# Weights of a two-step graph network: turned by DMA transposes in place of TensorE

### What is the reference?

```python
S = S + eye(n); R = S / clip(S.sum(axis=1), 1e-12)
Xf, Xa = h, h                                  # h = relu(layernorm(x))
for s in range(2):
    logits = (Xa @ W1) @ W2 @ (Xa @ W3).T
    A = softmax(top_p(logits, 0.9))
    Xf, Xa = R @ Xf, A @ Xa
    Z = Z + Xf @ U1s[s] + Xa @ U2s[s]
out = x + layernorm(h + Z) * gamma + beta
```

### Which lines change?

A block of weights is split while it still lies in rows in SBUF. ScalarE writes the f16 high part of a chunk over rows that are no longer needed, GpSimd writes the low part (f32 minus high) over the f32 chunk itself, so the high part of the next chunk waits for the low part of this one. Then the sync engine issues a DMA transpose of both parts (128 x 1024 f16) into the ring slot; chunk 0 takes two transposes. The turning, the product with minus the identity and their PSUM tiles are gone. adj is loaded in 7 pieces, each after the R chunk that lay there has landed. The reciprocal of adj's row sums goes from VectorE to GpSimd (an integer guess and four Newton steps), `take_logits` goes into the middle of the search, and the ring of R parts in step 1 goes from 4 slots to 3.

```diff
+        def parts_of(c):
+            s, kind, n, q = block_at(c)
+            k = 2 if kind == "R" else n % len(E[s])
+            rows = (E0, E1, AD)[k]
+            a, w = q * CHUNK, len(blocks[q]) * P
+            halfs = rows[:, :].bitcast(f16)
+            hi = halfs[:, 2 * a - w:2 * a] if q else first_hi[s][n % 2 if s else k]
+            return rows[:, a:a + w], hi, halfs[:, 2 * a:2 * a + w]
...
+            def turn(c):
+                slot, m = c % RING, len(blocks[c % NG])
+                sp.wait_ge(parted, c + 1)
+                if c >= RING:
+                    sp.wait_ge(used, c - RING + 1)
...
+                    both = rows[:, :].bitcast(f16)[:, 2 * a - w:2 * a + w]
+                    sp.dma_start_transpose(ring[slot][:, 0:2 * m, :], both).then_inc(landed[slot], 16)
...
+            def lo_part(c):
+                whole, hi, lo = parts_of(c)
+                pool.wait_ge(hi_made, c + 1)
+                nc.gpsimd.tensor_tensor(lo, whole, hi, ALU.subtract).then_inc(parted, 1)
...
+            def adj_recip_of(n):
+                pool.wait_ge(adj_summed, 2 * (n + 1))
...
+                for k in range(4):
+                    nc.gpsimd.tensor_scalar(tmp_r, col["row_scale"], col["row_sum"], 2.0, ALU.mult, ALU.subtract)
+                    pool.drain()
+                    last = nc.gpsimd.tensor_scalar(col["row_scale"], tmp_r, col["row_scale"], -1.0, ALU.mult, ALU.mult)
...
+            for n in range(T - 1):
+                for q in range(NG):
+                    lo_part(first_of("R", n) + q)
+                    if q == 5 and n >= 1:
+                        lo_of_Xa(n - 1)
+                if n >= 1:
+                    make_parts(T + n - 1, OWN)
+                for q in range(NG):
+                    lo_part(first_of("A", n) + q)
+                    if q == 4:
+                        lo_of_Xf(n)
                         add_eye(n + 1)
...
+                adj_recip_of(n + 1)
...
-            for p in range(T + 1):
-                if p + 1 < T:
-                    keep(p + 1)
-                if p >= 1:
-                    finish(p - 1)
+            for p in range(T + 2):
+                if p < T:
+                    if p >= 1:
+                        keep(p)
+                    for q in range(NG):
+                        lo_part(C0 + p * NG + q)
+                if p >= 2:
+                    finish(p - 2)
...
             def hi_part(c):
                 s, kind, n, q = block_at(c)
...
-                nc.scalar.activation(ring[slot][:, 0:m, 0:P], pT[c % 2][:, 0:m, :], ACT.Copy).then_inc(hi_made, 1)
-
-            def lo_part(c):
...
-                nc.scalar.activation(ring[slot][:, 0:m, P:2 * P], pT[c % 2][:, 0:m, :], ACT.Copy).then_inc(lo_left, 1)
...
+                if q > 0:
+                    act.wait_ge(parted, c)
+                whole, hi, _ = parts_of(c)
+                nc.scalar.activation(hi, whole, ACT.Copy).then_inc(hi_made, 1)
...
-            def turn(c):
...
-                    last = nc.tensor.matmul(pT[c % 2][:, b % GB, :], src[:, b * P:(b + 1) * P], ident[:, :],
-                                            is_transpose=True, start=(b % GB == 0), stop=False, skip_group_check=True)
...
-            def take_hi(c):
...
-                nc.tensor.matmul(pT[c % 2][:, 0:m, :], minus_eye[:, :], ring[c % RING][:, 0:m, 0:P],
-                                 start=False, stop=True, skip_group_check=True).then_inc(hi_taken, 1)
```

More of the change, by code:

```diff
@@ L105, in build_top_p_gnn @@
         U2 = sb("U2", [P, DC, D], f32)
-        RT = [U1[:, k, :].bitcast(f16).rearrange("p (b c) -> p b c", c=2 * P) for k in range(RING)]
+        RT = [U1[:, k, :].bitcast(f16).rearrange("p (b c) -> p b c", c=P) for k in range(RING_R)]
         E0, E1 = sb("E0", [P, NP], f32), sb("E1", [P, NP], f32)
@@ L113, in build_top_p_gnn @@
         choice = masked[:, :].bitcast(bf16)
-        unread = sb("unread", [P, N], u8)
-        ring = [sb(f"ring{i}", [P, GB, 2 * P], f16) for i in range(RING)]
+        unread = sb("unread", [P, 3328], u8)
+        first_hi = ([unread[:, k * 2 * CHUNK:(k + 1) * 2 * CHUNK].bitcast(f16) for k in range(3)],
+                    [U1[:, RING_R, k * CHUNK // 2:(k + 1) * CHUNK // 2].bitcast(f16) for k in range(2)])
+        ring = [sb(f"ring{i}", [P, 2 * GB, P], f16) for i in range(RING)]
         XN = [sb(f"XN{i}", [P, D], f32) for i in range(2)]
@@ L154, in build_top_p_gnn @@
         var_y, root_y, tmp_y, seed_y = [more_cols[:, 16 + k:17 + k] for k in range(4)]
-        side, factor = [more_cols[:, 20 + k:21 + k] for k in range(2)]
+        side, factor, seed_r, tmp_r = [more_cols[:, k:k + 1] for k in (20, 21, 27, 28)]
         middle = [more_cols[:, 22 + k:23 + k] for k in range(LEVELS)]
@@ L172, in build_top_p_gnn @@
         q_in = [sem("q_in0"), sem("q_in1")]
-        z_in, adj_in, rt_in = sem("z_in"), sem("adj_in"), [sem(f"rt_in{i}") for i in range(RING)]
+        z_in, adj_in, rt_in = sem("z_in"), sem("adj_in"), [sem(f"rt_in{i}") for i in range(RING_R)]
         ident_made, consts_made = sem("ident_made"), sem("consts_made")
@@ L181, in build_top_p_gnn @@
         t_moved, checked = sem("t_moved"), sem("checked")
-        turned, hi_made, hi_taken = sem("turned"), sem("hi_made"), sem("hi_taken")
-        lo_left, used = sem("lo_left"), sem("used")
+        hi_made, parted, used = sem("hi_made"), sem("parted"), sem("used")
+        landed = [sem(f"landed{i}") for i in range(RING)]
         RT_used = sem("RT_used")
@@ L203, in x_number, with landed_by, wait_landed, adj_parts @@
             return place[kind, n] if s == 0 else NB + 2 * n + (kind == "A")
+        def parts_of(c):
[6 more added lines that the diff above has]
+            return rows[:, a:a + w], hi, halfs[:, 2 * a:2 * a + w]
+        def landed_by(slot, c):
+            return 16 * sum(2 if d % NG == 0 else 1 for d in range(slot, c + 1, RING))
+        def wait_landed(eng, c):
+            for slot in range(RING):
+                eng.wait_ge(landed[slot], landed_by(slot, c))
+        def adj_parts(n):
+            return 1 + NG * n if n < T - 1 else 1 + NG * (n - 1) + NG * (len(TAIL_PARTS) + 1)
         x_chunks = (range(0, 4), range(4, 14), range(14, T - 1))
@@ L259, in load_z, with load_adj @@
                 sp.dma_start(zt[:, :], h_plus_z[n, :, :]).then_inc(z_in, 16)
-            def load_adj(n):
-                sp.wait_ge(turned, last_of("R", n - 1) + 1)
+            def load_adj(n, q):
+                a, b = q * CHUNK, min(N, (q + 1) * CHUNK)
                 if n == T - 1:
-                    for a, b in TAIL_PARTS:
-                        sp.dma_start(AD[a:b, 0:N], adj[full + a:full + b, :]).then_inc(adj_in, 16)
-                else:
-                    sp.dma_start(AD[:, 0:N], adj[n * P:(n + 1) * P, :]).then_inc(adj_in, 16)
+                    for lo, hi in TAIL_PARTS:
+                        sp.dma_start(AD[lo:hi, a:b], adj[full + lo:full + hi, a:b]).then_inc(adj_in, 16)
+                    sp.dma_start(AD[TAIL:P, a:b], adj[0:P - TAIL, a:b]).then_inc(adj_in, 16)
+                else:
+                    sp.dma_start(AD[:, a:b], adj[n * P:(n + 1) * P, a:b]).then_inc(adj_in, 16)
@@ new lines, in turn @@
+            def turn(c):
[3 more added lines that the diff above has]
+                    sp.wait_ge(used, c - RING + 1)
+                stored = stores_before(c, slot)
+                if stored:
+                    sp.wait_ge(slot_stored[slot], 16 * stored)
+                _, hi, lo = parts_of(c)
+                if c % NG:
+                    s, kind, n, q = block_at(c)
+                    a, w = q * CHUNK, m * P
+                    rows = AD if kind == "R" else E[s][n % len(E[s])]
+                    both = rows[:, :].bitcast(f16)[:, 2 * a - w:2 * a + w]
+                    sp.dma_start_transpose(ring[slot][:, 0:2 * m, :], both).then_inc(landed[slot], 16)
+                else:
+                    sp.dma_start_transpose(ring[slot][:, 0:m, :], hi).then_inc(landed[slot], 16)
+                    sp.dma_start_transpose(ring[slot][:, m:2 * m, :], lo).then_inc(landed[slot], 16)
@@ L293, in _ @@
             load_z(0, 0)
[L295 to L310, removed]
-                        store_rt(n, q)
[L312 to L316, removed]
+            for c in range(C0 + 16):
+                for kind, n in order0:
+                    q = c - first_of(kind, n) - 2
+                    if kind == "R" and 0 <= q < NG - 1:
+                        store_rt(n, q)
+                        if q > 0 and n + 1 < T:
+                            load_adj(n + 1, q - 1)
+                        if q == NG - 2:
+                            store_rt(n, q + 1)
+                            if n + 1 < T:
+                                load_adj(n + 1, q)
+                                load_adj(n + 1, q + 1)
+                if c < C0:
+                    turn(c)
+                if c == RING:
+                    load_q(0, 2)
+                for kind, n in order0:
```

(212 more changed lines are left out.)

126 lines of the change are left out of this document (39 added, 87 removed).

### Where does the old version spend its time?

The page is one execution under the profiler, slowest core; times in us unless marked ns, Lnnn a source line. Parts: engine busy times, 40 slices in busy tenths (PEclk is TensorE's granted clock), DMA queues, the critical chain, the costliest instruction groups (busy, mean ns, idle before and its releaser), DMA issues. The chain is left out here.

```text
span 3347.1 us, 43375 instructions
## 1 busy us (share of the span) xinstructions
PE 2895.2 (86%) x13650; PEld 1474.1 (44%) x13650; DVE 2507.8 (75%) x5234; ACT 2088.3 (62%) x3231; POOL 1033.3 (31%) x865
## 2 busy tenths in 40 slices
PE   4559995799999999999976467999999999999997
PEld 3424552355555555555532233444444444444443
DVE  4386768767676767676735888888888888888882
ACT  4434442344454545444426566999999999999961
POOL 3401211121111111121200005555546464646464
PEclk7679997899999999999988788999999999999999
DMA  5311211121222212121205011222222222222222
GB/s 187 98 44 64 98 61 47 54 98 64 83 79 73 89 67 94 64 98 64 95 30 175 22 47 58 81 92 82 91 82 89 91 82 92 91 92 80 91 86 73
DMA packets 150853, 271.38 MB, mean 81 GB/s; under 512 B 28940, under 2 KB 48908, under 8 KB 147209
## 3 DMA queue, kind: packets, MB, share of 16 engines
q1 hardware_dynamic: 150536, 267.89, 24.3%
HBM read 188.60 MB, written 79.23 MB: 80 GB/s over the span
## 5 line engine op out<-in xcount | busy, mean ns | idle before, releaser
L589 ACT ACTIVATE ring<-pT 128x512 f16<-128x512 f32 (+1 forms) x546 | 307.6, 563 | 761.2 <-PE pT L1121 760.2
L763 DVE SCALAR_TENSOR_TENSOR masked<-E,cols 128x3327 bf16<-128x3327 f32 x166 | 615.8, 3710 | 22.2 <-POOL E L444 8.0
L1135 PE MATMUL pA<-XA,ring 128*128 128x512 f16 x1352 | 517.2, 383 | 61.7 <-ACT XN L606 61.7
L1136 PE MATMUL pA<-XA,ring 128*128 128x512 f16 x1352 | 516.7, 382 | 0.0
L1137 PE MATMUL pA<-XA,ring 128*128 128x512 f16 x1352 | 516.4, 382 | 0.0
L1111 PE MATMUL pL<-K,qs 128*128 128x512 bf16 (+1 forms) x1092 | 266.0, 379 | 157.1 <-DVE E L752 125.6
L1072 PE MATMUL pZ<-U,xT 128*128 128x512 f32 x832 | 375.9, 595 | 3.5 <-DMA U<-in_L_gnn_U_dram 2.9
L431 POOL TENSOR_TENSOR xah<-XN,xah 128x512 f16<-128x512 f32 x26 | 98.0, 3768 | 840.7 <-ACT XN L606 840.7
L595 ACT ACTIVATE ring<-pT 128x512 f16<-128x512 f32 (+1 forms) x546 | 309.4, 567 | 0.0
L444 POOL TENSOR_TENSOR E<-masked,E 128x512 f32<-128x512 bf16 (+1 forms) x126 | 133.2, 1093 | 515.8 <-DVEq L1031 515.8
L1121 PE MATMUL pT<-ident,E 128*128 128x128 f32 x1144 | 179.5, 277 | 125.2 <-DVE cols L997 54.1
(11 more groups left out here) (197 smaller groups left out, 5534.5 us busy)
## 6 DMA issues: line engine op xcount, KB each, us to landing
U<-in_L_gnn_U_dram SPq DMA_DIRECT2D x54, 1024.0 KB, 5.2
AD<-in_adj_dram SPq DMA_DIRECT2D x25, 1663.5 KB, 7.3
rt_dram<-ring SPq DMA_DIRECT2D x156, 256.0 KB, 2.3
U<-rt_dram SPq DMA_DIRECT2D x156, 256.0 KB, 2.7
zt<-h_plus_z SPq DMA_DIRECT2D x52, 256.0 KB, 2.9
h_plus_z<-XN SPq DMA_DIRECT2D x26, 256.0 KB, 2.3
xa_next<-xah SPq DMA_DIRECT2D x26, 256.0 KB, 2.0
h_plus_z<-zt SPq DMA_DIRECT2D x26, 256.0 KB, 2.3
```

What stands on the lines that cost most here:

```text
L589: nc.scalar.activation(ring[slot][:, 0:m, 0:P], pT[c % 2][:, 0:m, :], ACT.Copy).then_inc(hi_made, 1)
L763: nc.vector.scalar_tensor_tensor(out=choice[:, 0:N], in0=e, scalar=c["t"], in1=e, op0=ALU.is_gt, op1=ALU.mult, accum_out=c["mass"])
L1135: nc.tensor.matmul(acc[:, :], w[:, 0:P], xhi, start=(b == 0), stop=False)
L1136: nc.tensor.matmul(acc[:, :], w[:, 0:P], xlo, start=False, stop=False)
```

### What were the times without the change?

| what | before |
|---|---|
| median of 3 runs (lowest to highest) | 3347.1 us (3345.73 to 3348.8) |
| the profiled execution: its own time / span | 3349.11 / 3347.1 us |
| mean granted TensorE clock | 0.945 |
| busy: TensorE / VectorE / ScalarE / GpSimd | 86% / 75% / 62% / 31% |
| ScalarE copy of a 512-column chunk out of PSUM, line 589 | 563 ns |
| ScalarE exp over half a row (1664 columns), line 534, in 2400 to 2800 us | 1687 ns |
| DMA store of a 256 KB chunk of turned R: issue to landing | 2.3 us |

### What happened to the run time?

New time over old: 1.0559, so slower.

The changed kernel takes 3534.55 us (median of 4 runs, 3520.64 to 3537.85) against 3346.41 us before: a ratio of 1.0559, 95% interval 1.0525 to 1.0594, 188 us more. The profiled execution took 3520.64 us, the shortest of the four and 14 us under their median; its span is 3518.8 us, 171.7 more than before.

What follows compares the result with a forecast made beforehand. A ScalarE-GpSimd chain was to replace TensorE as step 0's bound: 26, 12, about 7 and about 10 make 55 to 58 us a pair, no gain; step 1 adds 25 us, transposes a little: 3380 us, between 3190 and 3640.

Steps and rivals of the forecast that it cites:

- TensorE alone: Step 0: without turning and the product with minus the identity, TensorE by itself would allow 49 us a pair.
- a new chain between ScalarE and GpSimd: Step 0: each high part waits for the low part before it; 55 to 58 us a pair, no gain over 57.
- the 10 that were named: Step 0: four VectorE passes fall on the low parts of A and hold GpSimd, about 10 us a pair.
- sums and scaling of adj: Step 0: four ScalarE passes of 1.7 us and about 5 us of small GpSimd steps between, 12 us a pair.
- GpSimd gets 8 us more and ends later: Step 1: GpSimd's added work and later end cost about +1 us a block, +25 us in all.
- the latency of the transposes: DMA transposes: a little time added, priced by no row; over 4 us each, 14 would set the pair, time passing 3500.
- eight in a row: DMA transposes: at 1309 ns per 128x128 transpose, eight would make 10 us a chunk, an estimate no run showed.
- the way to the other side: Step 0: GpSimd's holds fall where nothing waits, 26 pairs save 8 us each, 3140 us; chance of faster 0.38.

### Why the prediction had the way right and the size wrong

The main cause of the 188 us: the low part of each chunk became a GpSimd subtraction that reads SBUF, with ScalarE's next high part waiting for it, and such an instruction and VectorE's instructions with two inputs in SBUF hold each other up. With zeros written by ScalarE in place of the low part, and everything else of the change kept, the kernel took 3201.2 us against 3534.6, less than the 3346.4 of before; with GpSimd kept in its place but writing zeros without reading, 3280.1 us.

- The prediction said that TensorE alone, without the turning, would allow 49 us a pair. That was right: with zeros written by ScalarE the pair took 50.8 us, with TensorE at full clock.
- It said that a new chain between ScalarE and GpSimd takes 55 to 58 us a pair, no gain over 57. The mechanism was right, the sum too small. The pair took 60.8 us, 3.6 more than before, about 84 us over step 0. The hold itself was not what was missed: VectorE's passes stretched A's low parts from 1.17 to 2.79 us on average over the full chunks behind the first, about 8 us a pair over all seven, against the 10 that were named; 3.5 of the seven were held, where four passes were counted. But the sum left TensorE out of the chain: TensorE waited 5.5 us a pair for rows of Xf that ScalarE takes only after A's fifth high part, and A's products, the logits and VectorE's search stood behind that. Taking these rows earlier, with nothing else changed, gave 57 us back, 2.3 us a pair; the other 1.3 us stay open.
- It counted sums and scaling of adj as 12 us of the chain. As a term of a sum that does not hold: with 2.7 us cut from them the median fell by 16 us where 70 would have come off, and with 7 us of other small GpSimd work out of the way nothing was gained, because the next engine's wait filled most of the gap. That the predicted sum came near the pair owed something to chance.
- It said that in step 1 GpSimd gets 8 us more and ends later, about +1 us a block, +25 in all. This step failed. The block grew by 4.1 us (54.5 to 58.6), and the rest of the kernel took 88 us more. The prediction counted the hold in one direction only, as a delay of GpSimd; in step 1 VectorE sets the pace, and GpSimd's reads stretched VectorE's own instructions by 3.8 us a block. About half of that, 1.8 us, came from the low parts on VectorE's passes: the one-column step after a pass took 0.64 us in place of 0.17. The other 2.0 us are what "ends later" led to: GpSimd's finishing of output rows, pushed behind the low parts, landed on VectorE's scan over the row, which took 7.43 us in place of 7.09, and two one-column instructions behind it took 1.0 us in place of 0.2. With zeros written by ScalarE all of these went back and the block took 54.9 us; with GpSimd writing without reading only the first half went, and the block took 56.9 us. A GpSimd order with the finishing ahead of the low parts was not run.
- It added a little for the latency of the transposes. That was not needed: transposes of half the bytes left the time where it was (3530 us). The Trainium skill's price for one 128x128 transpose by DMA is 1309 ns ("VectorE: DVE Perf Modes", section "The three transpose paths"); eight in a row would take 10 us, an estimate that the prediction named and did not use. Measured, eight in one transfer landed 3.1 us after issue on A and 3.6 on R (medians), so that price does not add up eight times here.
- As the way to the other side it named 3140 us, if GpSimd's holds fall where nothing waits. They did not. That figure is near the 3201 us of the kernel without GpSimd in the chain, so TensorE's saving was sized well, and what the holds cost was in the wrong place.

Against 3380 us forecast, 155 us are missing: about 84 from step 0, where no gain and no loss was expected, and about 63 from step 1 (88 less the 25 named). Both are read from an execution 14 us under the median, which with the few us named for the transposes makes up the rest.

### What carries over to other kernels?

Before work goes to an idle GpSimd, look in the trace at the length of its instructions inside and outside VectorE's two-input passes, and count the hold in both directions: GpSimd's work gets longer, and so does VectorE's, which costs most where VectorE sets the pace. Look also at what the new work pushes back on the same engine, and onto which of VectorE's instructions that then falls. Work split between two engines with a handoff per chunk runs at the pace of the held one. An engine that is not held may be the better place: ScalarE wrote its zeros in 0.63 us a chunk; how long it would take for the true low part no run shows. When a chain crosses several in-order engines, a shortened link may give nothing: look for the wait that takes over before adding up durations.

### What did the hardware show that was not expected?

- GpSimd's memset ran in 0.95 us inside VectorE's two-input pass, while its subtraction, which reads SBUF, took up to 4.6 us beside such passes, in place of 1.16. The Trainium skill, "SBUF — State Buffer", section "Who interferes with whom", says that a VectorE instruction with two SBUF inputs contends with a GpSimd instruction that reads SBUF, not with one that only writes it. The traces of the changed kernel and of the one that writes zeros from GpSimd agree. The section adds that the order of issue decides who blocks. The trace of the changed kernel agrees: a low part that started 0.70 us into a pass ended 1.0 us after it, and a pass that started 0.17 us into a low part took 4.47 us in place of 3.69.
- The hold reaches one-column instructions of VectorE with two inputs: 0.64 us in place of 0.17 after a pass, and 1.0 in place of 0.2 after the scan, when a larger GpSimd instruction that reads SBUF got in between. One with a single input stayed at 0.21 us, and beside GpSimd's one-column instructions of the kernel before the first kind kept its 0.17.
- A transpose of 128 x 1024 f16 from SBUF to SBUF landed 3.1 us (A) or 3.6 us (R) after issue beside the other traffic, against 2.3 us of a plain 256 KB store before the change. 546 chunks of them cost the kernel nothing that a halving would show.
- With the waits, the mean granted clock in step 0 (800 to 1200 us) fell from 1.00 to 0.92. TensorE stood idle for 2.9 us up to 1007.8 us, and from about 1008.2 its granted clock reads 0.50, that is 1.2 GHz, for 3.4 us; it reads 0.50 again from about 1015, in the 4.7 us of idle that end at 1017.0, until 1021.8 us. With the low parts off GpSimd the stretch was back at 1.00.
